# A second routing without its own barrier, its partition product on ScalarE, and earlier input products in the recurrence's last iteration

### Which function is being tuned?

```python
x = x + peer(moe1(x, cond))          # moe1: shared FFN + top 2 of 8 experts (256 wide)
                                     # peer: product keys, top 8 of 64 x 64, gated sum of rows
x = x + block2(lstm(x, h0=cond))     # lstm: 256 steps, hidden 256, batch 16

def lstm_step(h, c, xw_t):           # xw = x @ Wx + b, known ahead of the steps
    a = xw_t + h @ Wh
    i, f, o = sigmoid(a[:, :H]), sigmoid(a[:, H:2*H]), sigmoid(a[:, 2*H:3*H])
    c = f * c + i * tanh(a[:, 3*H:])
    return o * tanh(c), c

def block2(x):                       # 16 heads of 16, then a mixture of 8 experts (1024 wide)
    x = x + attention(layernorm(x)) @ w_o + b_o
    h = layernorm(x)
    topv, topi = top_k(h @ gate_w + gate_b, 2)
    ew = scatter(softmax(topv), topi)                       # 4096 x 8
    hid = relu(einsum('td,edf->etf', h, W1) + b1)
    return x + einsum('etd,te->td', einsum('etf,efd->etd', hid, W2) + b2, ew)
```

### What was edited?

In both routings the multiplication of the one-hot table by the partition number moves from VectorE to ScalarE (`invert_scalar`), and `invert_tensor` waits for that. The second routing loses the barrier ahead of it and follows the attention on every engine; its buffers and those of the attention are laid out by lifetime for that. Its `assign_experts_vector` comes after the four one-hot groups. The weights `W2` of experts 0 to 2 and the bias `b2` are loaded in slot 78 of the attention, not in and after the routing. Eight matmuls on a spare bank stand ahead of moe2. In the last iteration of the product-key layer the input products come one to two turns sooner.

```diff
-            e.wait_ge(iv, v + 2)
-            e.tensor_scalar(bk[:, g, 0], bk[:, g, 0], pcol, None, ALU.mult).then_inc(iv, 1)
+
+        def invert_scalar(e, v0, g, bk):
+            e.wait_ge(s["iv"], v0 + 4 + 2 * g)
+            e.activation(bk[:, g, 0], bk[:, g, 0], ACT.Copy, scale=pcol).then_inc(s["iv_p"], 1)
 
         def invert_tensor(e, v0, g, b, oh, bk):
-            e.wait_ge(s["iv"], v0 + 5 + 3 * g)
+            e.wait_ge(s["iv_p"], (0 if v0 == 0 else 4) + g + 1)
...
                 for c in range(4):
                     silu_scalar(e, n, c)
+                    if n == 2:
+                        invert_scalar(e, 0, c, a_bk)
...
+        def x1_at(i):
+            return 0 if i == NBLK - 1 else 1
...
-                    if past and jp == 1:
+                    if past and jp == x1_at(i):
                         x1_tensor(e, i - 1)
-                    if past and jp == 3:
+                    if past and jp == x1_at(i) + 2 - (i == NBLK - 1):
                         xw_tensor(e, i - 1, 0)
-                    if past and jp == 4:
+                    if past and jp == x1_at(i) + 3 - (i == NBLK - 1):
                         xw_tensor(e, i - 1, 1)
...
-                    if past and k == 2:
+                    if past and k == 1 + x1_at(i):
                         xw_vector(e, i - 1)
...
+            elif x < 3:
+                e.wait_ge(s["vm"], 64)
...
+                if t == 78:
+                    for x in range(3):
+                        early_sync(e, 1, x, 0)
+                    e.dma_start(b2r, I["b2"]).then_inc(s["eb"], 16)
...
         def route_scalar(e):
             e.dma_start(b1, I["b1"]).then_inc(s["eb"], 16)
+            for g in range(4):
+                invert_scalar(e, 20, g, q_bk)
...
+            invert_start_vector(e, d, 3, 20, q_bu, q_bf)
+            for g in range(4):
+                invert_vector(e, 20, g, q_bf, q_oh, q_bk)
             assign_experts_vector(e, d, 3, end8, cmp_, eidf)
-            invert_start_vector(e, d, 3, 24, q_bu, q_bf)
-            for g in range(4):
-                invert_vector(e, 24, g, q_bf, q_oh, q_bk)
-            invert_end_vector(e, 24, 5, q_w)
+            invert_end_vector(e, 20, 5, q_w)
...
             e.dma_start(Wr1[:, 7], I["W1"][:, 7].rearrange("p a b -> p (a b)")).then_inc(s["ew1"], 16)
-            for x in range(3):
-                e.dma_start(Wr2[:, x], I["W2"][:, x].rearrange("p a b -> p (a b)")).then_inc(s["ew2"], 16)
...
         def moe2_tensor(e):
+            for h in range(8):
+                e.matmul(bank(3)[:, 0:256], ident, ident.unsqueeze(1).to_broadcast([128, 2, 128]), start=True, stop=True)
             head_tensor(e, 0)
...
         def moe2_sync(e):
-            e.dma_start(b2r, I["b2"]).then_inc(s["eb"], 16)
             e.wait_ge(s["acc"], 16 * NBK)
...
             attn_vector(e)
+            route_vector(e)
             stage_end(e, 2)
-            route_vector(e)
-            stage_end(e, 3)
             moe2_vector(e)
```

More of the change, by code:

```diff
@@ L163, in invert_vector @@
             iv = s["iv"]
-            v = v0 + 2 + 3 * g
+            v = v0 + 2 + 2 * g
             if g == 0:
@@ L187, in invert_end_vector @@
             e.tensor_copy(w[:, 0:2], bank(b)[:, 0:144].rearrange("p (v n) -> p v n", v=2)).then_inc(iv, 1)
-            e.wait_ge(iv, v0 + 15)
+            e.wait_ge(iv, v0 + 11)
             if pad is None:
@@ L193, in invert_end_vector @@
             e.scalar_tensor_tensor(w[:, 0], w[:, 1], 128.0, w[:, 0], ALU.mult, ALU.add).then_inc(iv, 1)
-            e.wait_ge(iv, v0 + 17)
+            e.wait_ge(iv, v0 + 13)
             e.tensor_scalar(sel[:, 1], w[:, 0], -4096.0, None, ALU.is_ge).then_inc(iv, 1)
             e.scalar_tensor_tensor(w[:, 1], w[:, 0], 8192.0, w[:, 2], ALU.add, ALU.add).then_inc(iv, 1)
-            e.wait_ge(iv, v0 + 19)
+            e.wait_ge(iv, v0 + 15)
             e.scalar_tensor_tensor(w[:, 0], sel[:, 1], -4096.0, w[:, 1], ALU.mult, ALU.add).then_inc(iv, 1)
             e.tensor_scalar(sel[:, 0], sel[:, 1], -1.0, 1.0, ALU.mult, ALU.add).then_inc(iv, 1)
-            e.wait_ge(iv, v0 + 20)
+            e.wait_ge(iv, v0 + 16)
             e.tensor_copy(dst, w[:, 1]).then_inc(iv, 1)
@@ L635, in moe1_vector @@
             invert_end_vector(e, 0, 7, a_w, a_pad)
-            e.wait_ge(s["iv"], 20)
+            e.wait_ge(s["iv"], 16)
             e.tensor_scalar(a_w[:, 0], a_w[:, 0], 4095.0, None, ALU.min).then_inc(s["iv"], 1)
-            e.wait_ge(s["iv"], 23)
+            e.wait_ge(s["iv"], 19)
             e.tensor_copy(tok, a_w[:, 0]).then_inc(s["iv"], 1)
@@ L641, in moe1_vector @@
             e.wait_ge(s["rg"], 12)
-            e.wait_ge(s["iv"], 24)
+            e.wait_ge(s["iv"], 20)
             e.wait_ge(s["we"], 32)
@@ L1298, in build @@
         qbs, kbs = take(2, 2), take(2, 2)
+        mx = [take(2, 2, 8) for _ in range(2)]
+        nmT = [take(512) for _ in range(2)]
+        OT = [take(4, 256) for _ in range(2)]
+        rs = take(32)
+        on, oT = take(2, 256), take(2, 256)
+        h2 = take(2, 256)
         xh = take(2, 256)
@@ L1302, in build @@
         QA = [[take(2, 256) for _ in range(2)] for _ in range(3)]
[L1303 to L1311, removed]
+        NXB, xb_at = 4, arena.at
         xb = [take(256) for _ in range(NXB)]
         dd = take(32)
+        va_at = arena.at
+        VA = take(3, 2, 16, 32)
+        PT = [take(4, 512) for _ in range(2)]
         assert arena.at <= WORDS - 10240
@@ L1981, in build @@
         q_bk = take(4 * 2 * 72 * 16, dt=f16).rearrange("p (g v t n s) -> p g v t n s", g=4, v=2, t=8, n=72)
-        assert arena.at <= WORDS - 16384
+        assert arena.at <= xb_at
+        b2r = take_at(WORDS - 16384 - 2048, 8, 256)
+        assert WORDS - 16384 - 2048 >= va_at
         NX = 4
@@ L1994, in build @@
         yt = [take(256) for _ in range(2)]
-        b2r = take(8, 256)
-        assert arena.at <= WORDS - 16384
+        assert arena.at <= xb_at
         def xs_count(n):
@@ L2003, in route_tensor @@
             for g in range(4):
-                invert_tensor(e, 24, g, 5, q_oh, q_bk)
+                invert_tensor(e, 20, g, 5, q_oh, q_bk)
         def route_scalar(e):
             e.dma_start(b1, I["b1"]).then_inc(s["eb"], 16)
+            for g in range(4):
+                invert_scalar(e, 20, g, q_bk)
         def route_vector(e):
@@ L2020, in route_vector @@
             assign_slots_vector(e, d, 3, q_one[0], q_one[1], cum, tot, pre_, nb8, sf)
+            invert_start_vector(e, d, 3, 20, q_bu, q_bf)
+            for g in range(4):
+                invert_vector(e, 20, g, q_bf, q_oh, q_bk)
             assign_experts_vector(e, d, 3, end8, cmp_, eidf)
-            invert_start_vector(e, d, 3, 24, q_bu, q_bf)
-            for g in range(4):
-                invert_vector(e, 24, g, q_bf, q_oh, q_bk)
-            invert_end_vector(e, 24, 5, q_w)
-            e.wait_ge(s["iv"], 44)
+            invert_end_vector(e, 20, 5, q_w)
+            e.wait_ge(s["iv"], 36)
             e.tensor_copy(tok, q_w[:, 0]).then_inc(s["iv"], 1)
@@ L2163, in moe2_vector @@
             e.wait_ge(s["qd"], 26)
-            e.wait_ge(s["iv"], 47)
+            e.wait_ge(s["iv"], 39)
             w1_vector(e, 0)
@@ L2207, in tensor @@
             attn_tensor(e)
+            route_tensor(e)
             stage_end(e, 2)
-            route_tensor(e)
-            stage_end(e, 3)
             moe2_tensor(e)
@@ L2228, in scalar @@
             attn_scalar(e)
+            route_scalar(e)
             stage_end(e, 2)
-            route_scalar(e)
-            stage_end(e, 3)
             moe2_scalar(e)
@@ L2249, in sync @@
             attn_sync(e)
+            route_sync(e)
             stage_end(e, 2)
-            route_sync(e)
-            stage_end(e, 3)
             moe2_sync(e)
```

### What did one profiled run look like?

One profiled execution on the slowest core, in us unless ns is written; L12 is line 12 of the kernel. 1 busy time (PEld: TensorE's weight loads), 2 busy tenths in 40 slices (PEclk: granted clock), 3 DMA queues, 4 the chain that ended last, 5 costly groups with the idle time before them and its releaser, 6 DMA issues.

```text
span 2996.1 us, 72634 instructions
## 1 busy us (share of the span) xinstructions
PE 2842.1 (95%) x28542; PEld 2191.8 (73%) x28542; DVE 1925.0 (64%) x6596; ACT 1205.0 (40%) x2713; POOL 480.3 (16%) x608
## 2 busy tenths in 40 slices
PE   8999969999999999999999999968999849999998
PEld 4895557777777777777777777546676539999998
DVE  4563577777777777777777776465777554444443
ACT  2332323343434343333333343235555515555554
POOL 0545200000000000000000000022434303333333
PEclk9999989999999999999999999999999959999999
DMA  3552300100001010101010100101221131222222
GB/s 140 180 156 81 136 1 23 33 27 29 32 25 37 23 33 23 33 23 33 23 34 23 34 31 29 41 28 42 83 83 51 48 120 31 38 36 38 38 36 32
DMA packets 94322, 148.90 MB, mean 50 GB/s; under 512 B 20048, under 2 KB 76240, under 8 KB 90896
## 3 DMA queue, kind: packets, MB, share of 16 engines
q1 hardware_dynamic: 73728, 107.83, 10.9%
q0 software_dynamic: 20112, 36.40, 5.9%
q10 hardware_dynamic: 144, 0.03, 0.0%
HBM read 95.93 MB, written 48.27 MB: 48 GB/s over the span
## 4 chain that ended last, share of the span: by engine, by line
PE 89%; DVE 6%; ACT 2%; DMA 1%; issue 1%; SPq 0%; POOLq 0%; DVEq 0%; ACTq 0%
PE ps L1003 16%; PE ps L822 15%; PE ps L2053 9%; PE ps L1068 8%; PE ps L2068 8%; PE ps L1037 4%; PE ps L984 4%; PE ps L418 2%; PE ps L429 2%; PE ps L1545 2%; PE ps L264 2%; PE ps L852 2%; PE ps L265 2%; PE ps L853 2%; PE ps L276 2%; PE ps L1501 2%
## 5 line engine op out<-in xcount | busy, mean ns | idle before, releaser
L822 PEld LDWEIGHTS ps<-arena 128*128 128x128 f32 x4096 | 537.3, 193 | 30.2 <-ACT arena L830 3.3
L1003 PE MATMUL ps<-arena 128*128 128x256 f32 x2048 | 550.3, 392 | 2.0 <-DVE arena L1013 1.0
L822 PE MATMUL ps<-arena 128*128 128x128 f32 x4096 | 540.3, 276 | 2.9 <-ACT arena L830 2.9
L1003 PEld LDWEIGHTS ps<-arena 128*128 128x128 f32 x2048 | 354.8, 190 | 163.5 <-issue 133.3
L830 ACT ACTIVATE arena<-ps 128x256 f32<-128x256 f32 x512 | 196.0, 383 | 547.3 <-PE ps L822 547.0
L1068 PE MATMUL ps<-arena 128*16 128x256 f32 x4096 | 271.5, 383 | 11.3 <-DVE arena L1098 10.7
L2053 PE MATMUL ps<-arena 128*128 128x128 f32 x2272 | 268.3, 277 | 0.7 <-DVE arena L2125 0.7
L2053 PEld LDWEIGHTS ps<-arena 128*128 128x128 f32 x2272 | 262.2, 194 | 1.2 <-DVE arena L2125 1.1
L1786 POOL MEMSET arena<- 128x3072 f32 x1 | 2.7, 2658 | 1601.4 <-PE ps L1003 1601.4
L2068 PE MATMUL ps<-arena 128*128 128x256 f32 x1136 | 256.8, 379 | 0.0
L1089 DVE SCALAR_TENSOR_TENSOR arena<-arena 128x128 f32<-128x128 f32 x256 | 73.8, 288 | 281.4 <-ACT arena L1080 281.4
(11 more groups left out here) (286 smaller groups left out, 4692.9 us busy)
## 6 DMA issues: line engine op xcount, KB each, us to landing
xw_scratch<-arena SPq DMA_DIRECT2D x32, 512.0 KB, 2.7
arena<-xw_scratch SPq DMA_DIRECT2D x256, 64.0 KB, 2.7
arena<-in_W SPq DMA_DIRECT2D x16, 1024.0 KB, 5.1
ys_scratch<-arena SPq DMA_DIRECT2D x71, 128.0 KB, 1.8
xn_scratch<-arena SPq DMA_DIRECT2D x32, 129.0 KB, 2.6
arena<-in_xT SPq DMA_DIRECT2D x8, 512.0 KB, 8.6
arena<-in_kinT SPq DMA_DIRECT2D x8, 512.0 KB
arena<-in_xtb SPq DMA_DIRECT2D x32, 128.0 KB, 2.2
```

Source lines behind the costliest of these rows:

```text
L822: m = e.matmul(bank(b)[:, 128 * i:128 * i + 128], kin[:, k, 2 * jp + i, :], xcT[:, k, 128 * blk:128 * blk + 128], start=(k == 0), stop=(k ...
L1003: m = e.matmul(bank(7)[:, 0:256], G[blk % 2][:, j, :], kout[:, j, :], start=(j == 0), stop=(j == 31))
```

### What were the times without the change?

| what | value |
|---|---|
| median time, 3 runs | 2998.0 us |
| the profiled execution, its own time | 2997.94 us |
| its span in the trace | 2996.1 us |
| busy: PE, DVE, ACT, POOL | 2842.1, 1925.0, 1205.0, 480.3 us |
| PE busy and granted clock, 1900 to 1950 us (end of the product-key layer) | 44.51 of 50 us, 0.97 |
| the same, 2400 to 2440 us (end of attention) | 18.55 of 40 us, 0.64 |
| the same, 2440 to 2480 us (second routing, first block of moe2) | 19.24 of 40 us, 0.55 |
| the same, 2480 to 2996 us (moe2) | 507.52 of 516 us, 1.00 |

### What happened to the run time?

The kernel needs nearly the same time, 0.44% less.

The changed kernel took 2984.49 us (median of 5 runs, 2982.55 to 2987.4) where the kernel before took 2998.0 us (5 runs, 2997.49 to 3001.99): a ratio of 0.9956, 95% interval 0.9942 to 0.9969, 13.5 us by the medians.

A forecast was written before the change was run, and what follows sets the result against it. TensorE bounds the kernel, but the change acts where it idles. Recurrence 3.5, second routing 6.2, bias 0.3, clock 2, less 1 in the first routing: 11 us off, 2987 us, between 2982.5 and 2991.

The forecast's parts named there:

- wait for the row store: Second routing: VectorE no longer waits for the row store, 2.62 us and its barrier, 3.1 us off together.
- expert table: Second routing: the table's four instructions leave the chain for the gap behind the last group, 1.8 us off.
- product on ScalarE: Second routing: four products of 0.53 us leave VectorE, 2.1 off; the last, later on ScalarE, costs 0.8 more.
- recurrence: Recurrence's last block: products come about 2.3 us sooner, most of the seed's wait goes, clock need not fall; 3.5 us off.
- first routing: First routing: the ScalarE product is ready about 0.4 us after TensorE wants it, four times; 1 us lost.
- bias load: Before moe2: the 5.02 us load ends little later than the first gather, so removing it gives only about 0.3 us.
- clock at the first expert block: Start of moe2: eight matmuls fill the wait, against 6.71 us at the lower clock; 2 of 3 us counted off.
- strongest way to the other side: Attention: 4 MB of loads delay row stores at 10 us per megabyte, time about 3004 us; slower by over 0.2%: 0.03.

### Why was the prediction right, and where its terms were off?

The time came out 13.5 us shorter where 11 was predicted, inside the range. The main cause is the second routing with the entry into the last expert stage: from the attention's last gate product to the second block's first expert product it went from 46.05 us to 35.58 in the traces, 10.5 us beside 13.5 in the medians. Of these, 3.2 are the wait for the row store, 1.9 the expert table, 1.8 the product on ScalarE, 0.7 the entry (from the end of the routing to the first expert product) and 2.9 the clock in the first block; the prediction had 8.5 for them. The rest is the recurrence, 3.6 off, less 0.9 lost in the first routing. The sum of the stretches is 13.2 where 11 was predicted, so that most terms were right and some too small.

- **The recurrence** was put at 3.5 us: products out sooner, no wait of the seed (the activation that puts a step's input products into PSUM), no fall of the clock. The last iteration lost 3.6. With the old turns put back into the changed kernel the seed waited 2.76 us for the DMA again and the iteration grew from 27.3 to 29.6 us, with the clock up; in two traces of the kernel before it was 30.9 and 31.0 us with the clock down. The mechanism was right, and the clock's part of it is not fixed. What the turns are worth in all stays open: with the old ones put back the median was 2990.37 us, 5.9 above the changed kernel's, and that iteration explains 2.3 of it. The new margin is thin: the seed follows ScalarE's last activation by 0.1 us.
- **The wait for the row store**, 3.1 us, is gone: the routing starts 0.07 us behind the start of the attention's last gate product instead of 3.29, so 3.2.
- **The expert table**, 1.8 us: with it put back first the routing took 27.09 instead of 24.86 us. That is 2.2, of which 0.4 is the last of the four groups of one-hot matmuls, part of it at the lower clock (1.64 against 1.21 us).
- **The product on ScalarE** was put at 1.3 us net: 2.1 off VectorE, 0.8 back because the last product ends later. With it put back on VectorE the routing took 1.84 us more in the one trace. The groups of one-hot matmuls were 3.03 instead of 2.47 us apart, three times 0.56, as predicted; the loss at the end failed to come. The product does take 1.25 us, inside the estimate, and the last matmuls start 0.7 us later behind their group, but they took 1.21 and not 2.10 us: the clock had come up by then. With the groups 2.47 us apart it came up within the four in all five traces (with the expert table first, in the fourth only; with the old turns in the recurrence it was partly down again in the fourth, 1.84 us), and 3.03 us apart in none of three. The estimate took TensorE's times from the trace of the kernel before and did not ask whether they would stay. With the products on VectorE the eight matmuls, too, were longer at the lower clock (6.72 against 5.30 us) and the entry grew by 1.4 us, so the product's place was worth 3.3 us in all (38.84 against 35.58). That is one trace of each; the changed kernel with the old turns took 36.40 in this stretch, so some 0.8 of the 3.3 may be chance.
- **The bias load** was put at 0.3 us. With it put back behind the routing, along with the expert table's place, the entry took 7.61 instead of 6.86 us: 0.75. The second gather, and no longer the bias, ends the wait now.
- **The clock at the first expert block** was put at 2 of 3 us. It fell from 6.76 to 3.86 us, 2.9. Without the eight matmuls it was 5.34, so they are worth 1.5 in the block (1.6 with the entry), and 1.4 came without them; what brought these was not isolated. The Trainium skill (TensorE: Matmul & The Clock Gate, part 1) says that the number of matmuls at the lower clock varies from run to run of one kernel; the traces agree: the same second one-hot group took 1.54 and 1.66 us in two kernels that are alike up to there, and 2.06 in a third that differs from them in the recurrence alone.
- **The first routing** was put at 1 us lost and lost 0.87; with its products on VectorE it took 26.16 us again.
- **The strongest way to the other side** was that 4 MB of loads ahead of the row stores in one queue, at 10 us a megabyte, would hold the stores and the last expert's weights until some 15 us after the routing. Half of it came: stores that landed after 3.8 us at most take up to 11.0. But the four loads took some 13 us in all and not 40: the last of them landed 11.8 us after its issue. SyncE gets past its wait for the stores at 2438.9 us, the last weights land 4.7 us after that, the routing ends at 2456, and it no longer waits for the stores. With the barrier put back the kernel took 2992.52 us, 8.0 more than the changed one, and VectorE waited 8.60 us where it had waited 3.13 before the change. So the early loads are free only without the barrier. Whether the weights had to be loaded early at all is not shown: in the kernel before, the same three loads of W2 had landed by about 2447 us, 15 us ahead of the routing's end, and the lost barrier with these loads left in their old place was not run.

The term that was too small is thus above all the clock, twice: in the routing's own matmuls and in the first expert block.

### What carries over to other kernels?

Ahead of a stretch that is a chain of short steps, price TensorE's work at the clock which the new spacing will give it: groups 0.56 us closer together came with a clock that rose, not at the same place in every execution, and that was worth about as much as the instructions saved. Before loads are moved ahead into a queue, ask who waits for the small stores behind them; moved early and with the barrier kept, these loads lengthened the wait at it from 3.13 to 8.60 us. And compare executions by stretches between the same instructions: spans that differ by 10.5 us held 13.2 us of effect and several microseconds of scatter both ways.

### What did the runs show of the hardware?

GpSimd's issue of a gather depended on what VectorE did. In the changed kernel VectorE copied weights (1.23 us each) while the first two gathers were issued, and these took 1.65 and 1.61 us; with the bias loaded late VectorE stood still and they took 1.06 and 0.96. The timeline of the changed kernel:

```profile
2456.91 1.65 POOL L206 DMA_INDIRECT arena<-xn_scratch,arena  x1 [36.83 <-DVEq L73]
2457.21 1.23 DVE L2141 COPY arena<-arena 128x2048 f32 x1 [1.08 <-issue]
...
2458.42 1.22 DVE L2141 COPY arena<-arena 128x2048 f32 x1
...
2458.86 1.61 POOL L206 DMA_INDIRECT arena<-xn_scratch,arena  x1 [0.30 <-issue]
2460.77 0.94 POOL L206 DMA_INDIRECT arena<-xn_scratch,arena  x1 [0.30 <-issue]
```

The third, with no copy beside it, takes 0.94. As the second gather now ends the wait at the start of moe2, some of what the earlier bias gives is lost again here; how much was not tried. The Trainium skill (SBUF — State Buffer, section on its two separate sides) says that such a float32 copy on VectorE holds a port that GpSimd needs to write the descriptors of its DMAs; the times above agree.

Two traces of the same code differed at the end of the recurrence and the start of attention, and so did the granted clock. In the windows from 60 to 90 and 90 to 110 us behind the residual sum of block 31, the last of the product-key layer, it was 1.00 and 0.92 in the changed kernel, which took 491.6 us from that sum to attention's last gate product, and 0.94 and 0.83 in the kernel without the eight matmuls, which is the same code up to there and took 496.4. Of those 4.8 us, 3.7 had come by 120 us behind the sum. TensorE was busy for 17.4 and 17.9 of the 30 us, and for 18.7 and 19.0 of the 20.
